# Field-pair interaction and a small tower: two blocks of 512 examples in place of four of 256

**Profiler page.** One profiled execution on the slowest core, in us unless ns is written; L12 is line 12 of the kernel. 1 busy time (PEld: TensorE's weight loads), 2 busy tenths in 40 slices (PEclk: granted clock), 3 DMA queues, 4 the chain that ended last, 5 costly groups with the idle time before them and its releaser, 6 DMA issues.

```text
span 416.1 us, 10154 instructions
## 1 busy us (share of the span) xinstructions
PE 405.0 (97%) x3421; PEld 255.8 (61%) x3421; DVE 297.1 (71%) x281; ACT 252.4 (61%) x1862; POOL 237.8 (57%) x251
## 2 busy tenths in 40 slices
PE   7878999999999999999999999999999999999997
PEld 4556565667676576667757576666756575654442
DVE  6456788787978979787979888787878878840000
ACT  3138767858569685873786885719979577102221
POOL 6877777777777757777776777677767300000000
PEclk9988999999999999999999999999999999999999
DMA  6555644131191101211121113111311020000000
GB/s 174 160 173 172 222 136 127 26 80 28 27 218 41 26 21 28 78 27 28 33 74 24 28 27 77 27 24 26 77 28 27 15 50 2 2 2 0 2 0 1
DMA packets 18266, 24.31 MB, mean 58 GB/s; under 512 B 6387, under 2 KB 11767, under 8 KB 17958
## 3 DMA queue, kind: packets, MB, share of 16 engines
q1 hardware_dynamic: 10406, 15.64, 12.8%
q0 software_dynamic: 7808, 8.01, 8.3%
HBM read 19.44 MB, written 0.00 MB: 47 GB/s over the span
## 4 chain that ended last, share of the span: by engine, by line
PE 91%; POOL 5%; DMA 2%; issue 1%; ACT 0%
PE u_ps L664 41%; PE z_ps L698 14%; PE u_ps L685 12%; PE z_ps L704 7%; PE u_ps L745 7%; POOL nat L416 5%; PE t_ps L621 4%; PE u_ps L765 3%; PE u_ps L671 2%; DMA nat<-tbl,ids_sb 1%; DMA ids_sb<-ids 1%; PE t_ps L651 0%; PE u_ps L773 0%; ACT y_sb L552 0%
## 5 line engine op out<-in xcount | busy, mean ns | idle before, releaser
L416 POOL DMA_INDIRECT nat<-tbl,ids_sb x244 | 236.6, 970 | 88.3 <-issue 56.2
L584 DVE TENSOR_TENSOR prod<-u_ps,rows 128x1024 f32<-128x1024 f32 x184 | 213.4, 1217 | 55.0 <-PE u_ps L664 55.0
L501 ACT ACTIVATE pass_prod<-pass_prod 128x64 f32<-128x64 f32 x896 | 214.4, 243 | 24.7 <-DVE pass_prod L595 24.7
L664 PE MATMUL u_ps<-rows,k_sb 64*128 64x256 f32 x1472 | 176.8, 387 | 0.0
L501 ACT ACTIVATION_READ_ACCUMULATOR pass_prod<-pass_prod 128x1 f32 x896 | 169.9, 190 | 0.0
L664 PEld LDWEIGHTS u_ps<-rows,k_sb 64*128 64x128 f32 x1472 | 139.5, 188 | 45.7 <-DVE pass_prod L595 13.4
L595 DVE TENSOR_TENSOR pass_prod<-u_ps,nat 128x1024 f32<-128x1024 f32 x56 | 67.2, 1212 | 8.0 <-PE u_ps L685 8.0
L685 PE MATMUL u_ps<-k_sb,rows 64*128 64x256 f32 x448 | 62.6, 398 | 0.6 <-ACT rows L489 0.6
L698 PE MATMUL z_ps<-prod,sel 128*32 128x512 f32 x512 | 61.6, 598 | 0.0
L489 ACT ACTIVATE rows<-t_ps 128x512 f32<-128x512 f32 (+1 forms) x38 | 19.6, 517 | 61.3 <-PE t_ps L621 56.7
L685 PEld LDWEIGHTS u_ps<-k_sb,rows 64*128 64x128 f32 x448 | 41.4, 189 | 14.5 <-DVE prod L584 9.5
(11 more groups left out here) (44 smaller groups left out, 69.9 us busy)
## 6 DMA issues: line engine op xcount, KB each, us to landing
by_self<-rows SPq DMA_DIRECT2D x32, 128.0 KB
nat<-tbl,ids_sb POOLq DMA_INDIRECT x244, 2.4
k_sb<-kern SPq DMA_DIRECT2D x3, 768.0 KB, 4.0
k_sb<-kern SPq DMA_DIRECT2D x2, 640.0 KB, 3.8
k_sb<-kern SPq DMA_DIRECT2D x1, 1152.0 KB
k_sb<-kern SPq DMA_DIRECT2D x2, 512.0 KB, 3.9
rows<-w SPq DMA_DIRECT2D x1, 1024.0 KB, 6.4
rows<-tbl SPq DMA_DIRECT2D x4, 224.0 KB
```

Of the source, the lines that this page charges most:

```text
L416: pool.indirect_dma_start(nat_of(m, n)[:, h * EMBED:(h + 1) * EMBED], None, tables[f], bass.IndirectOffsetOnAxis(ids_sb[:, col:col + 1], 0 ...
L501: op = nc.scalar.activation(of, of, ACT.Copy, accum_out=z_nat[:, b % 2, s, row:row + 1])
L584: nc.vector.tensor_tensor(to, u, by.unsqueeze(1).to_broadcast([P, 2, 2, SIZE]), ALU.mult).then_inc(prod_ready, 1)
L664: op = nc.tensor.matmul(u[:, h, :], k_sb[part, k_of(d), side, :], rows[part, tile, cols_of(b)], start=True, stop=True)
```

**Old kernel.**

| | before |
|---|---|
| time, median of three | 415.52 us |
| the profiled execution: time / span in the profile | 417.89 us / 416.1 us |
| TensorE matmul busy | 405.0 us, 97% |
| VectorE busy | 297.1 us, 71% |
| ScalarE busy | 252.4 us, 61% |
| GpSimd busy (indirect gathers, 244 of them) | 237.8 us, 57% |
| granted TensorE clock, 20 to 40 us / from 40 us on | 0.83 / 1.00 |
| TensorE matmul busy, 0 to 10, 10 to 20, 20 to 40, 40 to 60 us | 7.76, 8.68, 15.06, 20.00 us |

**Task.**

```python
# 1024 examples, 32 fields, embeddings of 64 numbers, 496 field pairs
e = stack([tbl_f[ids[:, f]] for f in range(32)], axis=1)     # (1024, 32, 64)
p, q = e[:, ROW], e[:, COL]                                  # the 496 pairs
z = sum(einsum('bpj,ipj->bpi', p, kernel) * q, axis=-1)      # (1024, 496)
h = concatenate([z, dense_ctx], axis=1)                      # (1024, 512)
h = maximum(h @ W_top1 + b_top1, 0)                          # 512
h = maximum(h @ W_top2 + b_top2, 0)                          # 256
y = h @ W_top3                                               # (1024, 1)
```

**Modification.**

`SIZE` goes from 256 to 512. A piece is now one side of a double: two weights on 512 columns in place of four on 256, and it fills the same 1024 columns of PSUM. There are 192 pieces and 56 passes in all, before and after. The sums over partitions are made per double, four matmuls of 512 columns, 96 of them where there were 96 quads with as many columns. A burst still holds four pieces; it ends on a piece with n % 4 == 1 where it was 3, and its sums reach up to two pieces back, not four. A tile of a block takes 8 gathers and 4 transposes, where it took 4 and 2. The rows of tiles 0 and 1 are held for both blocks outside the ring `nat`. The first block's products are those of tiles 2, 3 and 4 again, ahead of the gathered tiles 0 and 1, and are 512 columns wide; ScalarE makes three of the eight one-hot chunks of each, VectorE five.

```diff
-SIZE = 256
+SIZE = 512
...
-QUADS = ND // 2
-SLOTS = 16
-ZGROUPS, ZROWS = 2, 4
+SLOTS, ZROWS = 16, 4
...
-    q, first = divmod(d, 2)
-    column_tile = 32 * (2 * first + bank)
-    return (side, column_tile + 2 * q + half) if q < SLOTS else (2, column_tile + 16 * side + 2 * (q - SLOTS) + half)
+    return d // SLOTS, 32 * (2 * side + bank) + 2 * (d % SLOTS) + half
...
-URING, PRING, CRING, RING, LANES = 3, 8, 3, 8, 8
+URING, PRING, CRING, RING, LANES = 3, 6, 3, 4, 8
 BURST = 4
-def quads_behind(n):
-
-    return range(max(0, n // 2 - 3), n // 2 - 1) if n % BURST == BURST - 1 else range(0)
+def sums_behind(n):
+
+    return range(max(0, n // 2 - 2), n // 2) if n % BURST == 1 else range(0)
...
-FRONT = (2, 3, 0, 4, 1)
-BY_PRODUCT = tuple(m for m, tile in enumerate(FRONT) if tile >= 2)
-PRODUCTS, FIRST_SMALL = len(BY_PRODUCT), 4
+FRONT = (2, 3, 4, 0, 1)
+PRODUCTS, FIRST_SMALL = 3, 4
+BY_PRODUCT = range(PRODUCTS)
+
+SPLIT = ((0, 112), (112, PART))
+
+BY_VECTOR = 5
+BY_SCALAR = CHUNKS - BY_VECTOR
...
+IN_TURN = [m for m in range(LOOKED_UP) if tile_at(m)[1] >= 2 and m not in BY_PRODUCT]
+
+
+def tiles_in_front(m):
+
+    place = IN_TURN.index(m) if m in IN_TURN else 0
+    return max(0, m - LANES + 1, IN_TURN[place - RING] + 1 if place >= RING else 0)
+
+
+
+
+AHEAD = 60
 def pieces_in_front(m):
-    return max(0, (4 * m - AHEAD) * (ND + NP) // (4 * TILES))
-
-
-
-PAUSES = {5: 2, 6: 4}
+    return max(0, (2 * SUBS * m - AHEAD) * (2 * ND + NP) // (2 * SUBS * TILES))
+
+
+
+PAUSES = {4: 1, 5: 3}
...
-            self.issued = max(self.issued, self.done[n - RING] if n >= RING else 0, self.through[pieces_in_front(n)]) + 2 * SUBS * GATHER
...
+            self.issued = max(self.issued, self.done[tiles_in_front(n) - 1] if tiles_in_front(n) else 0, self.through[pieces_in_front(n)]) + 2 * SUBS * GATHER
...
-        if n % BURST == BURST - 1:
+        self.append((b, p, None))
+        self.pieces += 1
+        if n % BURST == 1:
...
-        while count > 0 and self.open and self.open[0][0] <= len(self.order) - 1 - distance:
+
+        while count > 0 and self.open and self.open[0][0] <= len(self.order) - 1 - distance and self.open[0][1] <= self.folds:
...
-        nat01 = sb("nat01", [P, 2, SUBS, 2, P])
-        prod = sb("prod", [P, PRING, 2, 2, SIZE])
-
-        with nc.sbuf_tensor("id_row", [1, 2 * SIZE * PRODUCTS], f32r) as id_row, nc.sbuf_tensor("one_row", [1, PART], f32r) as one_row:
+        nat01 = sb("nat01", [P, BLOCKS, SUBS, 2, P])
+
+        with nc.sbuf_tensor("id_row", [1, 2 * SIZE * PRODUCTS], f32r) as id_row:
             pass
-        pass_prod = sb("pass_prod", [P, CRING, 2, 2, SIZE])
-        z_nat = sb("z_nat", [P, 2, SUBS, P])
+        prod = sb("prod", [P, PRING, 2, SIZE])
+        pass_prod = sb("pass_prod", [P, CRING, 2, 2, 2 * P])
+        z_nat = sb("z_nat", [P, SUBS, P])
...
-        u_ps = pb("u_ps", [P, URING, 2, 2, SIZE])
-        t_ps = pb("t_ps", [P, 2, SUBS, P])
-        z_ps = pb("z_ps", [P, 2, SIZE])
-
-        id_ps = [u_ps[0:PART, URING - 1, n].rearrange("p h n -> p (h n)") for n in range(2)]
-        u_flat = u_ps.rearrange("p r h s n -> p (r h) (s n)")
+        u_ps = pb("u_ps", [P, URING, 2, SIZE])
+        t_ps = pb("t_ps", [P, SIZE])
+        z_ps = pb("z_ps", [P, SIZE])
+        id_ps = u_ps[0:PART, URING - 1]
...
+            return nat01[:, b, s, tile, :] if tile < 2 else nat[:, IN_TURN.index(m) % RING, s, :]
...
-                if m >= LANES:
-                    pool.wait_ge(transposed, m - LANES + 1)
-                if tile == 0 and b >= 2:
-                    pool.wait_ge(prod_ready, AT[b - 2, None, NP - 1] + 1)
+                if tiles_in_front(m):
+                    pool.wait_ge(transposed, tiles_in_front(m))
...
+                    if b > 0:
+                        act.wait_ge(z_transposed, b)
...
+            def make_ones(t):
+                for c in range(BY_VECTOR, CHUNKS):
+
+                    nc.scalar.activation(ones[t % 2][c], id_numbers[:, t], ACT.Abs, scale=-1.0, bias=row_number[0:PART, c:c + 1]).then_inc(distance_ready, 1)
+                for c in range(BY_VECTOR, CHUNKS):
+
+                    act.wait_ge(distance_ready, t * BY_SCALAR + c - BY_VECTOR + 1)
+                    nc.scalar.activation(ones[t % 2][c], ones[t % 2][c], ACT.Relu, scale=-1.0, bias=1.0).then_inc(ones_by_act, 1)
...
+            for t in range(PRODUCTS):
                 dve.wait_ge(ids_copied, t + 1)
-                nc.vector.tensor_scalar(ones[n], id_numbers[:, t], row_number[0:PART, c:c + 1], None, ALU.is_equal).then_inc(ones_ready, 1)
-
-            def multiply_double(n, b, d):
-                u, a = u_ps[:, n % URING], b * ND + d
+                if t >= 2:
+
+                    dve.wait_ge(transposed, t - 1)
+                for c in range(BY_VECTOR):
+                    nc.vector.tensor_scalar(ones[t % 2][c], id_numbers[:, t], row_number[0:PART, c:c + 1], None, ALU.is_equal).then_inc(ones_by_dve, 1)
...
+            def multiply_piece(n, b, p):
+                d, side = divmod(p, 2)
+                u, a = u_ps[:, n % URING], b * 2 * ND + p
                 to = prod[:, a % PRING]
                 dve.wait_ge(u_ready, n + 1)
                 if a >= PRING:
                     dve.wait_ge(summed, (a - PRING) // 2 + 1)
-                one, two = DOUBLES[d]
-                if two is not None:
-                    by = rows[:, one[1]:two[1] + 1:two[1] - one[1], cols_of(b)]
-                    nc.vector.tensor_tensor(to, u, by.unsqueeze(1).to_broadcast([P, 2, 2, SIZE]), ALU.mult).then_inc(prod_ready, 1)
+                if DOUBLES[d][1] is not None:
+                    by = rows[:, DOUBLES[d][side][1], cols_of(b)]
+                    nc.vector.tensor_tensor(to, u, by.unsqueeze(1).to_broadcast([P, 2, SIZE]), ALU.mult).then_inc(prod_ready, 1)
...
+                for s in range(SUBS):
+                    op = nc.tensor.transpose(t_ps[:, s * P:(s + 1) * P], nat_of(m, s), ident[:])
+                op.then_inc(transposed, 1)
...
+                pe.wait_ge(small_table_in[m], 16 * 2 * len(SPLIT))
+                if m >= 2:
                     pe.wait_ge(rows_ready, m - 1)
                 for c in range(CHUNKS):
-                    pe.wait_ge(ones_ready, t * CHUNKS + c + 1)
+                    if c < BY_VECTOR:
+                        pe.wait_ge(ones_by_dve, m * BY_VECTOR + c + 1)
+                    else:
+                        pe.wait_ge(ones_by_act, m * BY_SCALAR + c - BY_VECTOR + 1)
                     for h in range(2):
-                        op = nc.tensor.matmul(place[EMBED * h:EMBED * (h + 1)], small[2 * t + h][:, c],
-                                              ones[t * CHUNKS + c][:, SIZE * h:SIZE * (h + 1)], start=c == 0, stop=c == CHUNKS - 1)
+                        op = nc.tensor.matmul(place_of(m)[EMBED * h:EMBED * (h + 1), :], small[2 * m + h][:, c], ones[m % 2][c][:, h],
+                                              start=c == 0, stop=c == CHUNKS - 1)
...
+            def interact(n, b, p):
+                d, side = divmod(p, 2)
+                u = u_ps[:, n % URING]
                 if n >= URING:
                     pe.wait_ge(prod_ready, n - URING + 1)
                 pe.wait_ge(rows_ready, rows_needed(b, tile_of(d)))
-                for side in range(2):
-                    u = u_ps[:, n % URING, :, side, :]
-                    if DOUBLES[d][1] is not None:
-                        tile = DOUBLES[d][side][0]
+                if DOUBLES[d][1] is not None:
+                    tile = DOUBLES[d][side][0]
+                    for h in range(2):
+                        part = slice(EMBED * h, EMBED * (h + 1))
+                        op = nc.tensor.matmul(u[:, h, :], k_sb[part, k_of(d), side, :], rows[part, tile, cols_of(b)], start=True, stop=True)
...
+            def add_up(double):
+                b, d = divmod(double, ND)
+                g, slot = divmod(d, SLOTS)
+                if slot == 0 and double > 0:
+                    pe.wait_ge(z_out, b * (ZROWS - 1) + g)
+                pe.wait_ge(prod_ready, AT[b, 2 * d + 1, None] + 1)
+                for k in range(4):
+                    op = nc.tensor.matmul(z_ps[32 * k:32 * k + 32, :], sel[:, 30 - 2 * slot:62 - 2 * slot], prod[:, (2 * double + k // 2) % PRING, k % 2],
+                                          start=slot == 0, stop=slot == SLOTS - 1)
```

More of the change, by code:

```diff
@@ L33 @@
 ND = len(DOUBLES)
-QUADS = ND // 2
-SLOTS = 16
-ZGROUPS, ZROWS = 2, 4
+SLOTS, ZROWS = 16, 4
 NP = len(IN_PASSES) // 2 * SUBS
 SUMS = 16
-assert NK == 62 and ND == 48 and QUADS == 24 and NP == 14 and len(IN_PASSES) * 8 + DENSE == P
+assert NK == 62 and ND == (ZROWS - 1) * SLOTS and NP == 28 and len(IN_PASSES) * 8 + DENSE == P
 def k_of(d):
@@ L118, in lane_count @@
     return 32 * SUBS * (m // LANES + (m % LANES not in BY_PRODUCT))
-AHEAD = 30
+IN_TURN = [m for m in range(LOOKED_UP) if tile_at(m)[1] >= 2 and m not in BY_PRODUCT]
[3 more added lines that the diff above has]
+AHEAD = 60
 def pieces_in_front(m):
```

(186 more changed lines are left out.)

113 lines of the change are left out of this document (39 added, 74 removed).

**After the run.** The edit cost 4.6% of the run time.

The changed kernel takes 433.79 us, median of eight runs (433.27 to 434.47), and the kernel before, beside it, 414.86 us (413.44 to 416.0). The ratio is 1.0458, 95% interval 1.0441 to 1.0475: slower by about 19 us, past the upper end of the forecast range. In the last batch of experiments the changed kernel took 434.23 us again while the kernel before gave a median of 418.69 us there, so ratios to it are a little lower in the experiments. The first four variants ran on one chip and the last two runs, the changed kernel among them, on another; the kernel before took 418.75 us on the one and 418.69 us on the other. One of its seven runs in the last batch, 421.71 us, was in the slow state and is not in the ratios.

What follows compares the result with a forecast made beforehand. TensorE's own work bounds the kernel from about 36 us, gathers before that. Gathers add 25 us, early work returns 11; the 14 us lost becomes 8 to 12 net after gap filling and credit: 425 us, between 415 and 432.

Steps and rivals of the forecast that it cites:

- The sum: Start of the first block: 25 us later minus 11 us of extra early work, 14 us lost; 8 to 12 net.
- 512 columns do not make a piece cheaper, 0.86 us stays: Middle, TensorE: half the instructions on the same columns in all; if columns are the cost, a piece stays 0.86 us.
- The feared gain of 13 us from fewer instructions: Rival, middle: 184 ordinary pieces save about 0.07 us each, 13 us; kernel takes 411 us; faster was given 0.14.
- Twenty more gathers at 1.24 us put tile 7 25 us later: Start: 40 gathers instead of 20 for tiles 0, 1, 5, 6, 7, one per 1.24 us, 25 us later.
- So tile 7 lands at about 60 us: First block: tile 7, after which TensorE no longer starves, moves from 35.3 us to about 60 us.
- The products fit before tile 1 lands, near 29 us: Start: products double from some 5 us for the first to about 20 us for three, done before tile 1 lands.
- Work done before tile 7 rises from 10 to 21 us: First block: pieces and eight passes, where four were, can run before tile 7: roughly 21 us against 10.
- Part of the loss comes back as passes fill gaps; 8 to 12 us net: First block: passes filling gaps recover part of the 14 us lost, leaving 8 to 12 us net after the credit.
- A credit of 1 to 2 us for fewer changes of work: Block 0, TensorE: fewer changes between kinds of work save 1 to 2 us.

Runs made afterwards that it cites:

- The first four variants: Changed kernel without its two gather waits: 425.0 us; also with half the first gathers left out: 422.98 us; half the products: 425.01 us; both halves: 410.39 us.
- the last two runs: Kernel before with its 20 first gathers issued twice: 444.01 us; the changed kernel measured again, unaltered: 434.23 us.

**Why the prediction was right or wrong.**

The prediction was slower, 425 us between 415 and 432; the kernel takes 433.8 us, 8.8 us more. The direction and the place were right, and so was the main mechanism, a longer queue of gathers ahead of tile 7. The sum left out what else stops that queue.

The main cause is that in the first block TensorE waits for rows. Tile 7 is transposed at 64.5 us in place of 35.4 us, and from there on TensorE is busy almost to the end in both kernels. Issuing only the 20 extra gathers in the kernel before, with no work added to TensorE, cost 25.3 us; taking two waits out of the changed kernel's queue of gathers gave back 9.2 us; and with these waits out and half of the first gathers and half of the products left out the changed kernel took 410.4 us, less than the kernel before beside it (418.75 us). In all five versions of the changed kernel that were profiled for this the stretch from tile 7 to the last sum was 322.6 us, so the differences lie ahead of it.

- *512 columns do not make a piece cheaper, 0.86 us stays.* Right. Four pieces take 3.63 us in place of 3.65 us at half the instructions. The Trainium skill, "TensorE: Matmul & The Clock Gate", "Part 3: Packing small matmuls", says that matmuls packed on different rows of the array run together and take the duration of one plus about 4 ns for each further one. By that, an estimate, two 64-row matmuls on 512 columns cost what four on 256 do, and the trace agrees. The feared gain of 13 us from fewer instructions was, in the ordinary pieces, at most about 4 us (172.0 us for 180 pieces, 162.9 us for 175), and 1.7 us of that is one run of the kernel before at a granted clock of 0.66 (5.34 us in place of 3.65).
- *Twenty more gathers at 1.24 us put tile 7 25 us later.* Right; it was 24.9 us later when they were tried alone.
- *So tile 7 lands at about 60 us.* Wrong, it was transposed at 64.5 us. This is the step that failed. The diff has two waits of the gathers on the products (`PAUSES`: tile 1 behind the first, tile 5 behind the third), and the sum left them out by taking the queue as unbroken. The kernel before has two such waits as well, and there they cost nothing, as each gather starts 0.30 us behind the one ahead of it. In the changed kernel they stopped the queue for 9.5 us, and 9.2 us came back when they were removed. In the other direction, one gather that took 6.03 us before takes 1.02 us now, 5 us less: 25 + 9.5 - 5 is about the 29.1 us seen.
- *The products fit before tile 1 lands, near 29 us.* Wrong: they end at 33.0 us, and tile 1, when its gathers had no wait and the products were halved, was there at 25.9 us. At the rate of the third product, 7.0 us, three would take 21 us from 7.5 us on. The first took 9.9 us: its first matmul instructions took 1.06 us each in place of 0.59 us. That is not ScalarE's share of the chunks, for a first product of half the size without it took 5.9 us and the third 3.6 us; the granted clock is given as 1.00 there, and the reason is open. The second ended 1.2 us late because it waited for ScalarE's chunks. Since tile 5's gathers wait for the third product, the products entered the time through the queue of gathers. Halving them once that wait was gone gave nothing (425.01 against 425.0 us) as long as the gathers were whole, and 12.6 us once these were halved too (422.98 to 410.39 us): they are the next limit, close behind.
- *Work done before tile 7 rises from 10 to 21 us.* That is what it took (about 10 and 21 us on TensorE's timelines), with six passes and not the eight counted. But some of it ran at a lower clock between waits (0.50 from 45 to 50 us in the changed kernel), and what it saves later is its price at a granted clock of 1.00: 8 pieces and passes before and 15 after, 7 x 0.86 = 6.0 us more, with two sums 1.85 us and the transposes about 1 us, some 9 us and not 11.
- *Part of the loss comes back as passes fill gaps; 8 to 12 us net.* Wrong, and not drawn from any row. That work had been counted already among the pieces that run early.
- *A credit of 1 to 2 us for fewer changes of work.* Too small. The stretch behind tile 7 is 12.8 us shorter, with a wait of 2.4 us in it that was missed: at the end only one double of sums is left behind the last piece, and TensorE waits for VectorE's product of it. So 15.2 us went from it. Some 9 us are the work done ahead and 1.7 us the one run at the lower clock named above; the groups of transposes fell by 19.7 - 16.4 = 3.3 us, of which about 1 us is in the 9. The rest, some 2 us, was not followed.

The miss of 8.8 us adds up from these: tile 7 came 4.1 us later than counted; behind it 12.8 us were saved where the sum had 11 and some 4.5 more; and the medians lie 2.6 us further apart than the two profiled executions on which this account rests, less 0.7 us by which the median of the kernel before moved. That the changed kernel took 425.0 us without the two waits, the very time forecast, is in part luck: tile 7 was then transposed at 55.2 us, not at 60, and less came back behind it.

**What to carry to other kernels.**

Where the first block of a kernel is fed by a serial queue, a larger block puts more issues ahead of the tile after which the consumer no longer starves. Price that as the number of extra issues times their distance (here 20 at 1.24 us, and 25.3 us when tried alone), and subtract only the work that can run before, counted once and at what it would cost later. Read every wait in that queue in the diff, since one on another engine turns that engine's time into the queue's (here 9.2 us). Then ask what stands next behind the queue: here half of the gathers alone gave 2.0 us. And do not count on fewer instructions for the same columns: four pieces took 3.63 us here with 16 instructions and 3.65 us with 32.

**What the runs showed that was not expected.**

A lower granted clock while TensorE waits for rows can cost nothing. From 40 to 50 us the version without the two waits and with half of the products was granted 0.66, the one without the two waits alone 1.00, and both took 425.0 us. The matmuls at the lower clock did take longer, a piece behind tile 6 2.08 us in place of 1.13, but tile 7 was transposed at 55.33 and 55.19 us all the same. It is not free once the waiting ends: in the kernel before with its first gathers issued twice, the clock was 0.50 (1.2 GHz) from 60 to 65 us, and the first run of four pieces behind tile 7 took 6.38 us, where it takes 3.65 us later. In order, first for the version without the two waits, the windows (TensorE, weights, VectorE, ScalarE, GpSimd busy, granted clock, DMA share, GB/s):

```profile
40.00:50.00 10.00, 8.90 (x63) 4.35 (x60) 9.35 (x9) 8.79 (x68) 7.56 (x9) 1.00 0.41 131
```

```profile
40.00:50.00 10.00, 4.77 (x20) 2.74 (x24) 2.32 (x3) 3.62 (x28) 7.55 (x8) 0.66 0.29 79
```

In the kernel before, one gather ends with VectorE's one-hot chunks. The timelines of GpSimd and VectorE:

```profile
9.17 6.03 POOL L416 DMA_INDIRECT nat<-tbl,ids_sb  x1 [0.30 <-issue]
...
11.84 3.24 DVE L573 TENSOR_SCALAR k_sb<-prod,row_number 125x512 f32<-125x512 f32 x8
```

The gather ends at 15.20 us, 0.12 us after VectorE's last chunk at 15.08 us. With the first gathers issued twice one took 6.42 us and ended 0.11 us after the last chunk. The Trainium skill, "SBUF — State Buffer", section "SBUF: two separate sides", says that GpSimd cannot write the descriptors of its DMAs while VectorE runs an instruction in a two-port mode and so holds the port pair they share, and goes on about 115 ns after VectorE ends. This gather agrees; the two ahead of it, issued at 6.04 and 7.59 us under chunks of the same kind, do not, as they took 1.24 and 1.28 us. In the changed kernel the gathers beside the 1024-wide chunks take only about 1.02 us, and no run here shows why.

```profile
8.88 1.02 POOL L414 DMA_INDIRECT nat<-tbl,ids_sb  x1 [0.30 <-issue]
...
9.67 3.40 DVE L586 TENSOR_SCALAR k_sb<-prod,row_number 125x1024 f32<-125x1024 f32 x5
```

Whether this is also why the kernel before varies more between runs (414.92 to 420.7 us in one batch, the changed one 433.25 to 435.19 us) is open; it was not tried.
